# Causal attention with an expert FFN: scores from two float32r parts on row halves, mask added by TensorE, a head's maximum in two reductions

## What was changed

- q and k are cut into two float32r parts. A head's stack is 48 rows (and 2 for the maxima) for 96 (and 2); even heads of a group lie on partitions from 0, odd heads from 64. In bytes a group's stack is as large as before, and it comes by eight DMAs for six; the maxima by four for two.
- TensorE adds the mask of the scores in PSUM by matmuls of the identity with a bf16 mask tile (`hide`), as it already did for the transposed ones (`cover`).
- VectorE takes a head's maxima with two reductions, one over the 512-key tile and one over six blocks of 128 keys. The blocks are joined once a group.
- Where a step has both, the score tiles of head n + 7 and the transposed ones of head n alternate on TensorE (`both`); n + 7 and n lie on different halves.
- One remainder on VectorE makes the second part; the copy on ScalarE and the subtraction on GpSimd that made the middle and low parts are gone.

```diff
-    RUNS_Q = ((0, 1), (0, 1, 2), (0,))
-    RUNS_K = ((0, 1, 2), (0,), (0, 1))
+    RUNS_Q = ((0,), (0, 1))
+    RUNS_K = ((0, 1), (0,))
     KROWS = HD * sum(len(r) for r in RUNS_Q)
     KROWS_M = KROWS + 2
...
-        SP_OPEN = [("k", 0, 0), ("q", 0, 0), ("k", 0, 1), ("k", 0, 2), ("q", 0, 1), ("k", 1, 0), ("q", 0, 2),
-                   ("stack", "k", 0), ("stack", "q", 0), ("k", 1, 1), ("q", 1, 0), ("k", 1, 2), ("q", 1, 1),
-                   ("q", 1, 2), ("k", 2, 0), ("stack", "k", 1), ("k", 2, 1), ("stack", "q", 1),
-                   ("k", 2, 2), ("k", 3, 0), ("k", 3, 1), ("k", 3, 2), ("stack", "k", 2), ("stack", "q", 2),
-                   ("q", 2, 0), ("q", 2, 1), ("q", 2, 2), ("maxima", 0), ("stack", "k", 3), ("stack", "q", 3),
-                   ("q", 3, 0), ("q", 3, 1), ("q", 3, 2), ("maxima", 1)]
-
-
-
-
-
-
+        SP_OPEN = [("k", 0, 0), ("q", 0, 0), ("k", 0, 1), ("q", 0, 1), ("k", 1, 0), ("stack", "k", 0),
+                   ("stack", "q", 0), ("k", 1, 1), ("q", 1, 0), ("q", 1, 1),
+                   ("k", 2, 0), ("stack", "k", 1), ("k", 2, 1), ("stack", "q", 1),
+                   ("k", 3, 0), ("k", 3, 1), ("stack", "k", 2), ("stack", "q", 2),
+                   ("q", 2, 0), ("q", 2, 1), ("maxima", 0), ("stack", "k", 3), ("stack", "q", 3),
+                   ("q", 3, 0), ("q", 3, 1), ("maxima", 1)]
...
-                sp.wait_ge(scr_done[s], 16 * 3)
+                sp.wait_ge(scr_done[s], 16 * 2)
                 if g >= SLOTS:
                     sp.wait_ge(t_fill, 2 * GH * (g - SLOTS + 1))
-                r0 = 0
-                for run in (RUNS_Q, RUNS_K)[j]:
-                    sp.dma_start(aug[r0:r0 + len(run) * HD, g % SLOTS, j, :, :],
-                                 scr[s, h0:h0 + GH, 0:len(run), :, :].rearrange("h a d t -> (a d) h t")
-                                 ).then_inc(aug_done[g % SLOTS], 16)
-                    r0 += len(run) * HD
+                for side in range(2):
+                    r0 = side * HALF
+                    for run in (RUNS_Q, RUNS_K)[j]:
+                        sp.dma_start(aug[r0:r0 + len(run) * HD, g % SLOTS, j, :, :].bitcast(fp32),
+                                     scr[s, h0 + side:h0 + GH:2, 0:len(run), :, :].rearrange("h a d t -> (a d) h t")
+                                     ).then_inc(aug_done[g % SLOTS], 16)
+                        r0 += len(run) * HD
 
             def maxima(g):
 
                 sp.wait_ge(misc_act, act_no(("mT", g)))
-                for part in range(2):
-                    sp.dma_start(aug[KROWS + part:KROWS + part + 1, g % SLOTS, 0, :, :],
-                                 mrow[part * GH:(part + 1) * GH, g % 2, :]).then_inc(mdma_done[g % 2], 16)
+                for side in range(2):
+                    for part in range(2):
+                        row = side * HALF + KROWS + part
+                        first = part * GH + side * GH // 2
+                        sp.dma_start(aug[row:row + 1, g % SLOTS, 0, :, :].bitcast(fp32),
+                                     mrow[first:first + GH // 2, g % 2, :].bitcast(fp32)).then_inc(mdma_done[g % 2], 16)
...
-                nc.vector.scalar_tensor_tensor(out=rest[:, s % RS, :], in0=ps[:, PRE_BANK[PRE_AT[job]], :],
-                                               scalar=SCALE if job[0] == "q" else 1.0, in1=split[:, s, 0, :],
-                                               op0=ALU.mult, op1=ALU.subtract).then_inc(rest_done, 1)
+                nc.vector.scalar_tensor_tensor(out=split[:, s, 1, :], in0=ps[:, PRE_BANK[PRE_AT[job]], :],
+                                               scalar=SCALE if job[0] == "q" else 1.0,
+                                               in1=split[:, s, 0, :].bitcast(fp32),
+                                               op0=ALU.mult, op1=ALU.subtract).then_inc(low_done, 1)
...
             def head_max(n):
 
                 g, j = n // GH, n % GH
-                for k, tiles in enumerate(((3,), (2, 0), (1,))):
-                    dve.wait_ge(s_fill, 3 * n + k + 1)
-                    for qt in tiles:
-                        c = S_COL[qt]
-                        scores = ps[:, S0 + c // 512, c % 512:c % 512 + S_LEN[qt]]
-                        last = nc.vector.tensor_tensor_reduce(
-                            out=scores, in0=scores, in1=mask[:, SQ - S_LEN[qt]:SQ], scale=1.0, scalar=NEG,
-                            op0=ALU.add, op1=ALU.max, accum_out=mmax[:, g % 2, qt, j:j + 1])
-                    last.then_inc(s_free, 1)
+                own_max = mmax[:, g % 2, j, :]
+                dve.wait_ge(s_fill, 2 * n + 1)
+                nc.vector.tensor_reduce(own_max[:, 0:1], ps[:, S0, :], mybir.AxisListType.X, ALU.max
+                                        ).then_inc(s_free, 1)
+                dve.wait_ge(s_fill, 2 * n + 2)
+                blocks = ps[:, S0 + 1:S0 + 3, :].rearrange("p a b -> p (a b)")[:, 0:PCOLS - SQ]
+                nc.vector.tensor_reduce(own_max[:, 1:1 + (PCOLS - SQ) // P], blocks.rearrange("p (s k) -> p s k", k=P),
+                                        mybir.AxisListType.X, ALU.max).then_inc(s_free, 1)
                 if j == GH - 1:
                     if g >= 2:
                         dve.wait_ge(misc_fill, MISC_AT[("mT", g - 2)] + 1)
-                    dve.wait_ge(s_free, 3 * n + 3)
-                    nc.vector.tensor_scalar(mparts[:, g % 2, :, 0, :], mmax[:, g % 2, :, :], -1.0, None,
+                    four = mmax[:, g % 2, :, :]
+                    dve.wait_ge(s_free, 2 * n + 2)
+                    nc.vector.tensor_reduce(four[:, :, 2 * MSTEP], four[:, :, 1:4], mybir.AxisListType.X, ALU.max)
+                    nc.vector.tensor_reduce(four[:, :, 3 * MSTEP], four[:, :, 5:7], mybir.AxisListType.X, ALU.max
+                                            ).then_inc(m_join, 1)
+                    finals = four.rearrange("p h (q s) -> p q h s", s=MSTEP)[:, :, :, 0]
+                    dve.wait_ge(m_join, g + 1)
+                    nc.vector.tensor_scalar(mparts[:, g % 2, :, 0, :], finals, -1.0, None,
                                             ALU.mult).then_inc(m_high, 1)
                     dve.wait_ge(m_high, g + 1)
-                    nc.vector.scalar_tensor_tensor(out=mparts[:, g % 2, :, 1, :], in0=mmax[:, g % 2, :, :],
+                    nc.vector.scalar_tensor_tensor(out=mparts[:, g % 2, :, 1, :], in0=finals,
                                                    scalar=-1.0, in1=mparts[:, g % 2, :, 0, :],
                                                    op0=ALU.mult, op1=ALU.subtract).then_inc(m_done, 1)
...
-            def scores(n):
+            def scores_ready(n):
 
                 g, h = n // GH, n % GH
                 if h == 0:
-                    pe.wait_ge(aug_done[g % SLOTS], 16 * (len(RUNS_Q) + len(RUNS_K)) * (g // SLOTS + 1))
-                for k, tiles in enumerate(((3,), (2, 0), (1,))):
-                    if n >= 1:
-                        pe.wait_ge(s_free, 3 * (n - 1) + k + 1)
-                    for qt in tiles:
-                        c = S_COL[qt]
-                        last = nc.tensor.matmul(ps[:, S0 + c // 512, c % 512:c % 512 + S_LEN[qt]],
-                                                aug[0:KROWS, g % SLOTS, 0, h, qt * P:(qt + 1) * P],
-                                                aug[0:KROWS, g % SLOTS, 1, h, 0:S_LEN[qt]], start=True, stop=True)
-                    last.then_inc(s_fill, 1)
-
-            def scores_T(n):
+                    pe.wait_ge(aug_done[g % SLOTS], 16 * 2 * (len(RUNS_Q) + len(RUNS_K)) * (g // SLOTS + 1))
+
+            def score_tile(n, qt, start=True):
+
+                g, h = n // GH, n % GH
+                c, r0 = S_COL[qt], h % 2 * HALF
+                return nc.tensor.matmul(ps[:, S0 + c // 512, c % 512:c % 512 + S_LEN[qt]],
+                                        aug[r0:r0 + KROWS, g % SLOTS, 0, h // 2, qt * P:(qt + 1) * P],
+                                        aug[r0:r0 + KROWS, g % SLOTS, 1, h // 2, 0:S_LEN[qt]],
+                                        start=start, stop=False, skip_group_check=True)
+
+            def hide(bank, c, k):
+
+                return nc.tensor.matmul(ps[:, S0 + bank, c:c + k * P], identb[:],
+                                        mask[:, 0:k, :].rearrange("p a b -> p (a b)"), start=False, stop=True,
+                                        skip_group_check=True)
+
+            def scores_free(n, k):
+
+                if n >= 1:
+                    pe.wait_ge(s_free, 2 * (n - 1) + k + 1)
+
+            def scores_T_ready(n):
 
                 g, h = n // GH, n % GH
                 if h == 0:
-                    pe.wait_ge(mdma_done[g % 2], 32 * (g // 2 + 1))
+                    pe.wait_ge(mdma_done[g % 2], 64 * (g // 2 + 1))
                     if n == 0:
                         pe.wait_ge(maskT_done, 1)
-                for k, tiles in enumerate(((0,), (1, 3), (2,))):
-                    if n >= 1 and k < 2:
```

(135 more changed lines are left out.)

23 lines of the change are left out of this document (4 added, 19 removed).

## The program it belongs to

```python
q = (layernorm(x) @ Wq.T).reshape(2, 512, 16, 16).transpose(0, 2, 1, 3)
k, v = ...                                   # the same from the context, whose first 512 rows the mask leaves
scores = einsum('bhqd,bhkd->bhqk', q, k) * 16 ** -0.5
scores = where(arange(512)[:, None] >= arange(1024)[None, :], scores, -1e9)
x = x + (softmax(scores) @ v).transpose(0, 2, 1, 3).reshape(2, 512, 256) @ Wo.T
t = layernorm(x)
expert = argmax(t @ W_router)
y = gelu(t @ W1[expert] + b1[expert]) @ Wo_ffn + bo + t
out = x + layernorm(y) * gamma + beta
```

## The kernel as it stood

| | before |
|---|---|
| time, median of 3 | 251.31 us (249.99 to 252.07) |
| time of the profiled execution | 251.38 us |
| its span | 249.4 us |
| TensorE busy | 206.6 us, 83% |
| VectorE busy | 167.3 us, 67% |
| ScalarE busy | 126.6 us, 51% |
| GpSimd busy | 61.8 us, 25% |
| mean granted TensorE clock | 0.94 |
| DMA | 30.18 MB in 39,328 packets |

### Its profile

The page is one execution under the profiler, slowest core; times in us unless marked ns, Lnnn a source line. Parts: engine busy times, 40 slices in busy tenths (PEclk is TensorE's granted clock), DMA queues, the critical chain, the costliest instruction groups (busy, mean ns, idle before and its releaser), DMA issues.

```text
span 249.4 us, 4772 instructions
## 1 busy us (share of the span) xinstructions
PE 206.6 (83%) x1535; PEld 148.5 (60%) x1535; DVE 167.3 (67%) x501; ACT 126.6 (51%) x220; POOL 61.8 (25%) x108
## 2 busy tenths in 40 slices
PE   0788999899599997999838598999978899999900
PEld 0333357345253443556323497999978899999800
DVE  2463598998579999793535448869664688745380
ACT  2243633566246554445645287167776566674300
POOL 3664452000300003391520002034000023700063
PEclk9997999999799999999995799799999999999975
DMA  5816577829904130000399800347794333410001
GB/s 173 289 50 186 151 209 194 216 59 251 224 25 126 46 85 0 3 3 1 111 268 288 202 0 11 99 148 220 211 280 116 106 106 106 146 47 0 0 21 63
DMA packets 39328, 30.18 MB, mean 121 GB/s; under 512 B 2985, under 2 KB 37929, under 8 KB 39305
## 3 DMA queue, kind: packets, MB, share of 16 engines
q1 hardware_dynamic: 38104, 26.34, 38.5%
q0 software_dynamic: 1200, 3.55, 4.2%
HBM read 23.49 MB, written 6.30 MB: 119 GB/s over the span
## 4 chain that ended last, share of the span: by engine, by line
PE 50%; DVE 18%; DMA 7%; issue 7%; SPq 7%; ACT 5%; POOL 4%; ACTq 0%; DVEq 0%; POOLq 0%
PE ps L1218 19%; PE ps L1243 7%; DVE ps L750 6%; PE ps L1060 5%; PE ps L1113 4%; DMA aug<-mrow 4%; PE ps L1074 3%; PE ps L1091 3%; DMA sorted<-by_expert 2%; SPq L390 2%; PE ps L1142 2%; POOL rstd L461 2%; DVE rows_s L710 2%; PE ps L1156 2%; PE ps L1048 1%
## 5 line engine op out<-in xcount | busy, mean ns | idle before, releaser
L1218 PE MATMUL ps<-xsT,w1h 128*128 x320 | 63.1, 292 | 4.1 <-issue 4.1
L750 DVE CUSTOM_DVE_ANT_0 ps<-ps,mask 128x512 f32<-128x512 f32 (+3 forms) x128 | 58.5, 523 | 8.6 <-PE ps L1074 8.3
L1218 PEld LDWEIGHTS ps<-xsT,w1h 128*128 128x128 f32 x320 | 52.8, 198 | 4.6 <-issue 4.5
L673 ACT ACTIVATE g_ring<-ps,b1w 128x256 f32 x80 | 38.0, 475 | 30.5 <-PE ps L1218 29.1
L1218 PE MATMUL ps<-xsT,w1l 128*128 x160 | 46.4, 290 | 0.0
L648 ACT ACTIVATE pT<-ps 128x512 f32<-128x512 f32 x32 | 19.1, 597 | 35.5 <-PE ps L1097 35.4
L1091 PE MATMUL ps<-aug 98*128 98x512 bf16 (+3 forms) x128 | 29.1, 304 | 3.3 <-DMA aug<-mrow 2.8
L1218 PEld LDWEIGHTS ps<-xsT,w1l 128*128 128x128 f32 x160 | 31.8, 199 | 0.0
L1074 PE MATMUL ps<-aug 96*128 96x512 bf16 (+3 forms) x128 | 27.4, 304 | 3.1 <-DVE mmax L750 2.9
L1113 PE MATMUL ps<-pT,vaug 128*32 128x512 f32 (+3 forms) x256 | 24.9, 484 | 4.9 <-ACT pT L650 4.6
L457 POOL TENSOR_SCALAR veps<-mv 128x1 f32<-128x1 f32 (+1 forms) x18 | 4.8, 264 | 89.4 <-DVE mv L989 57.2
(11 more groups left out here) (117 smaller groups left out, 317.6 us busy)
## 6 DMA issues: line engine op xcount, KB each, us to landing
w1f<-in_w SPq DMA_DIRECT2D x80, 128.0 KB, 3.2
parts_scratch<-split SPq DMA_DIRECT2D x24, 128.0 KB
aug<-parts_scratch SPq DMA_DIRECT2D x16, 192.0 KB, 3.2
aug<-parts_scratch SPq DMA_DIRECT2D x16, 128.0 KB, 3.3
sorted<-by_expert SPq DMA_DIRECT2D x2, 514.0 KB, 6.0
rows_s<-in_x SPq DMA_DIRECT2D x2, 512.0 KB, 6.1
ctxT_s<-in_ctxT SPq DMA_DIRECT2D x2, 512.0 KB, 8.5
aug<-parts_scratch SPq DMA_DIRECT2D x16, 64.0 KB, 3.4
```

What stands on the lines that cost most here:

```text
L673: nc.scalar.activation(g_ring[:, i % 2, bass.ds(starts[j], W)], ps[:, h_bank(i, j), 0:W], ACT.Gelu, bias=b1w[:, i // IC, j, i % IC:i % IC ...
L750: last = nc.vector.tensor_tensor_reduce(out=scores, in0=scores, in1=mask[:, SQ - S_LEN[qt]:SQ], scale=1.0, scalar=NEG, op0=ALU.add, op1=AL ...
L1218: last = nc.tensor.matmul(bank, w[:, j, k, :], xsT[b][part][:, k, bass.ds(starts[j], W)], start=(k == 0 and w is high and part == 0), stop ...
```

## Expected

The prediction took VectorE to bound the steady attention loop: 16 steps at 0.35 us each save 5.6 us, and the opening's 2 to 3 us are lost to the DMA queue. 251.3 less 6 gives 245 us, range 237 to 253.

## On the chip

The edit cost 10.1% of the run time.

The change made the kernel slower: 279.88 us median of four (275.26 to 283.96) against 251.69 us. The ratio is 1.101, 95% interval 1.087 to 1.115. The profiled execution took 275.26 us, with a span of 273.5 us.

What follows compares the result with a forecast made beforehand.

Steps and rivals of the forecast that it cites:

- TensorE would not become slower than about 2.1 us per step: Attention loop: despite 512 more mask columns per head, partly overlapping halves keep TensorE within about 2.1 us per step.
- VectorE sets the pace: Steady attention loop: VectorE, busy 18.73 of 20.00 us, bounds it; 16 steps gain 0.35 us each, 5.6 us.
- the 1.5 forecast: VectorE's maximum of one head: two reductions over 1,280 columns take about 1.5 us, estimated, for 1.90 us before.
- Float32r costs little over the column rate: Score matmuls on TensorE: float32r stays near the column rate, judged by the experts' 119 ns for 256 columns.
- Halves may overlap: Score matmuls on TensorE: even and odd heads on different row halves may run together; part of it was counted on.
- The opening gains 2 to 3 us and loses them to the queue: First seven heads: 2 to 3 us gained from them and one split part fewer, lost again at the DMA queue.
- the feared way to the slow side: Maxima wait behind longer queue: 2 us in four groups less step gains, 3.6 at first; 255 us; chance slower 0.14.
- the 6.0 us forecast: DMA queue: issuing a group's 8 stacks and 4 maxima rises from 3.9 to about 6.0 us.

## Looking back

### Why the prediction was wrong

It forecast 245 us and a gain of 6 us; the kernel took 279.9 us, a ratio of 1.101 to the kernel before. A step below is one head of the attention loop, counted from one head's first exponential to the next's; the scores of head n + 7 and the transposed ones of head n are a pair where they alternate on the two row halves, and a head stands alone in the opening (scores of the first seven) and in the last seven steps (transposed scores).

The step that failed is the one on TensorE. The prediction let VectorE alone set the pace and entered what the change adds on TensorE (mask columns, float32r, row halves) with nothing in its sum: TensorE would not become slower than about 2.1 us per step. Between 80 and 100 us TensorE was busy for 19.31 of 20.00 us, some 2.3 us per step, where it had been busy for 17.87, some 2.1, and the steady steps 9 to 20 went from 2.32 to 2.42 us instead of falling; outside the steady steps the losses were far larger.

The main cause: TensorE had next to no time to spare, and the change made its score matmuls dearer. The largest part is float32r: at full height, in the order of before and with the clock of before, it made the kernel 13 us slower, of which some 10 are its own. The new order of the work and the row halves, with their lower clock, are the rest. Four kernels, each with one more part of the change, show it:

| | median, us | ratio to before, 95% interval | mean clock, profiled run | steps 9 to 20, us each | steps 20 to 24, us |
|---|---|---|---|---|---|
| mask added by TensorE, two reductions | 253.4 | 1.005 (1.000 to 1.010) | 0.939 | 2.36 | 15.1 |
| and float32r parts, matmuls at full height, order of before | 266.5 | 1.061 (1.056 to 1.067) | 0.936 | 2.76 | 15.2 |
| and the alternating order, 96 and 100 rows | 272.3 | 1.086 (1.076 to 1.095) | 0.920 | 2.73 | 22.6 |
| and row halves: the changed kernel | 279.9 | 1.101 (1.087 to 1.115) | 0.881 | 2.42 | 22.7 |

The scores of the second and third kernel are sums of two heads, in the same number of matmuls and columns. The second also loads 0.9 MB of zeros ahead, which hold up its first score matmul by about 3 us (31.23 us for 28.05 with halves in the same order); the third has no such load. So float32r costs some 10 us and the new order some 9, an estimate from the 13 and 6 us between the medians. Float32r matmuls and the transfers of the two parts came in together, and no run separates them. The last step is 8 us by the medians and 4 by the ratios.

That last step is a balance. The halves side by side save 0.3 us in each steady step. They lose where a head stands alone (in the opening a head takes 3.24 us; 2.73 at 96 rows and 2.55 in bf16, all at full clock), and they lose clock: 54 to 69 us run at 0.54, where the same order at 96 and 100 rows has 1.00, and 137 to 150 us at 0.50, there 0.87, with TensorE busy for 14.94 and 13.00 us of them. The controlled measurement of the clock is the kernel before with its bf16 score matmuls cut from 96 and 98 rows to 48 and nothing else altered: 309.3 us for 250.5, mean clock 0.733 for 0.94, and between 70 and 100 us TensorE busy for 30.00 of 30.00 us at 0.50. It is not only halves alone: from 54.7 to 66.6 us the changed kernel ran pairs at 0.50. With full height wherever one head stands alone the two stretches had 0.89 and 0.99, and the kernel took 273.6 us, about 6 of the 28 us less.

Span times mean clock, 249.4 x 0.94 = 234.4 us before and 273.5 x 0.881 = 241.0 us after, would put 17.5 of the 24.1 us between the two profiled spans down to the clock. This count is no price: for the bf16 kernel at 48 rows, whose matmuls are longer than those of before, it gives 307.5 x 0.733 = 225.4 us, and when the halves that stand alone were taken away it rose to 266.3 x 0.928 = 247.1 us.

Step by step:

- VectorE sets the pace, and 0.35 us less on it is 0.35 us less per step: wrong. With the mask and the reductions alone the kernel took 253.4 us, ratio 1.005. Between 80 and 100 us VectorE fell from 18.73 to 16.40 us of work, TensorE rose from 17.87 to 18.75, and the steps stayed at 2.36 us for 2.32. TensorE had 2.13 us free in those 20, about 0.25 us per step, and 512 mask columns take some 0.2 us of it. The two reductions were also mis-sized: 0.68 and 0.95 us, 1.63 together, for the 1.5 forecast.
- Float32r costs little over the column rate, from the experts' 119 ns for 256 columns: wrong for these matmuls. At full height 512 columns took 0.34 us, and 768 in three matmuls 0.50 us, for 0.22 us and some 0.33 us in bf16. The experts' row was read at 256 columns in an unbroken row of like matmuls; the scores alternate with short bf16 ones, and 512 float32r columns right behind a long float32r matmul took 0.24 us.
- Halves may overlap: they did, both starting at 88.51 us. But two times 512 columns took 0.44 us, just what two bf16 ones of full height take in sequence, so the overlap only paid back what float32r and the half height cost. Without it, in sequence on halves, the kernel took 348 us.
- The opening gains 2 to 3 us and loses them to the queue: wrong, it lost 6.4. The first of seven heads' maxima started at 29.78 us (29.51 before), and the first exponential at 53.35 us (46.93 before). TensorE waited 4.64 us for the first stack, ran at 0.50 from 28 to 34 us behind that wait, and then took 3.24 us per head. With the mask and the reductions alone the opening did gain 1.9 us.
- The last seven steps took 25.7 us for 19.2, at half clock from 137 to 160 us.
- The new order was left out of the sum and cost 5.1 us in steps 20 to 24 where it was tried: with the pair ahead of the x1 products (the attention output times Wo) they took 17.6 us for 22.7, and the kernel 274.3 us. Ahead of the change the scores of head n + 7 left TensorE before the x1 product, and VectorE had work while TensorE waited for it.
- The longer DMA queue, the feared way to the slow side, was sized right and did not bind: four maxima took 2.38 us to issue and eight stacks 3.58 us, the 6.0 us forecast. The pairs wait for both stack and maxima ahead of their first matmul; TensorE's idle time there was 4.6 us for the first stack and none for maxima.
- The clock did not occur in the sum at all, though the trace before had stretches at half clock behind idle TensorE (0.50 from 66 to 68 us, with TensorE busy for 1.16 of the 4 us ahead).

The Trainium skill, page "TensorE: Matmul & The Clock Gate", Part 1, says that the clock is set by how busy TensorE has been. By that rule alone no stretch in which TensorE is busy all the time would fall to half. The profile counts the halved stretches above as busy throughout, and in bf16 fewer rows were enough for them. Whether it is the fewer rows themselves, or short gaps at each change between half and full height that the modelled ends of matmuls hide, no run here separates.

### What to carry to other kernels

Before work moves from the busiest engine to another, read the other's busy share in the same stretch: 17.87 of 20.00 us left room for the mask columns and for nothing else. Here row halves of TensorE paid only while both ran together in the steady steps; a half alone was charged twice, by longer matmuls and by a lower granted clock, so look at the places where the pipeline fills and drains as well as at its middle. Take a matmul's price from rows with its own height, width and neighbours.

### What the runs showed of the hardware

- A half-height stream lowers the granted clock though the profile shows TensorE never idle: mean clock 0.733 with 48 rows and 0.94 with 96 to 98, bf16, all else equal.
- Pairs on both halves had a clock of 1.00 from 80 to 100 us, with products with v (attention weights times v, full height) between them, and 0.50 from 55 to 66 us without.
- Halves alone kept 1.00 from 37 to 52 us, where each head was followed by 1.9 us of full-height projections.
- At full clock, 512 columns with a short full-height bf16 matmul behind them: bf16 at 98 rows 0.22 us, bf16 at 48 rows 0.31 us, float32r at 96 to 128 rows 0.32 to 0.34 us, float32r at 48 rows 0.43 us. Right behind a long float32r matmul, float32r at 100 rows took 0.24 us.
- A float32r weight load of 128 columns took 193 to 203 ns in the mean, a bf16 one 97 to 99 ns.
- The load of zeros into 14 rows on each half of two slots was issued in 7.42 us by eight DMAs; with weights and a stack between them and the maxima in the queue, TensorE then idled for 13.33 us.
